# A global-context block that streams 16 samples: transfers of 2 MB, one half of the channels by 4096 columns, in place of 1 MB

**Profiler page.** How to read it: one execution, slowest core, us unless ns; L and a number is a source line. 1 busy time by engine, 2 the same in 40 slices (tenths; PEclk the granted TensorE clock), 3 DMA queues, 4 the chain that set the end, 5 groups by cost and what they waited for, 6 DMA issues and landing times.

```text
span 1326.4 us, 9951 instructions
## 1 busy us (share of the span) xinstructions
PE 991.7 (75%) x2204; PEld 410.7 (31%) x2204; DVE 939.5 (71%) x1701; ACT 831.1 (63%) x1025; POOL 0.7 (0%) x6
## 2 busy tenths in 40 slices
PE   9988877778777787777777768786777777778730
PEld 4433323323232232322223223232323333323210
DVE  5979776777677776677777767677676667777770
ACT  2368665766667576575766647666576566766661
POOL 0000000000000000000000000000000000000000
PEclk9989899998999999899999999989999899999975
DMA  9969999999999999999999999999999999999979
GB/s 355 408 212 414 417 418 421 420 420 419 420 421 421 420 421 420 411 419 421 408 420 411 421 411 394 420 411 420 410 418 420 383 420 408 419 420 411 420 305 388
DMA packets 140555, 537.68 MB, mean 405 GB/s; under 512 B 8913, under 2 KB 9169, under 8 KB 140497
## 3 DMA queue, kind: packets, MB, share of 16 engines
q1 hardware_dynamic: 74672, 285.23, 53.6%
q10 hardware_dynamic: 65824, 251.94, 46.6%
HBM read 268.70 MB, written 268.44 MB: 405 GB/s over the span
## 4 chain that ended last, share of the span: by engine, by line
DMA 55%; ACT 18%; PE 9%; DVE 8%; issue 5%; ACTq 2%; SPq 0%; DVEq 0%
DMA out_dram<-xs 36%; DMA xs<-in_x_dram 19%; ACT xs L245 12%; PE logits L191 8%; ACT exps L233 6%; DVE products L297 6%; DVE logits L290 2%; ACTq L250 2%; PE mapped L202 1%; ACT weights L239 0%; DVE weighted L310 0%; ACTq L231 0%; DVE context L322 0%; SPq L127 0%; ACTq L35 0%
## 5 line engine op out<-in xcount | busy, mean ns | idle before, releaser
L191 PE MATMUL logits<-xs,neg_w 128*128 128x512 f32 x2048 | 966.2, 621 | 239.4 <-DMA xs<-in_x_dram 237.4
L191 PEld LDWEIGHTS logits<-xs,neg_w 128*128 128x128 f32 x2048 | 385.6, 196 | 807.1 <-issue 770.0
L297 DVE SCALAR_TENSOR_TENSOR products<-xs,exps 128x1024 f32<-128x1024 f32 x512 | 605.0, 1220 | 12.5 <-issue 8.9
L245 ACT ACTIVATE xs<-xs,context 128x1024 f32<-128x1024 f32 x496 | 538.9, 1136 | 36.4 <-DVE context L322 36.4
L290 DVE TENSOR_SCALAR_CACHE_REDUCE logits<-logits,neg_b 128x1024 f32<-128x1024 f32 x256 | 330.6, 1291 | 307.0 <-PE logits L191 307.0
L233 ACT ACTIVATE exps<-logits,neg_max 128x1024 f32<-128x1024 f32 x256 | 285.3, 1114 | 366.0 <-DVE logits L290 311.3
L202 PE MATMUL mapped<-pooled,w2T 128*128 128x1 f32 x128 | 21.9, 292 | 48.4 <-DVE weighted L310 48.4
L233 ACT ACTIVATION_READ_ACCUMULATOR exps<-logits,neg_max 128x1 f32 x256 | 49.3, 193 | 0.0
L239 ACT ACTIVATE weights<-neg_max,neg_top 128x16 f32<-128x16 f32 x16 | 4.9, 308 | 62.7 <-DVE neg_top L305 62.7
L297 DVE DVE_READ_ACCUMULATOR products<-xs,exps 128x1 f32 x512 | 42.1, 82 | 0.0
L202 PEld LDWEIGHTS mapped<-pooled,w2T 128*128 128x128 f32 x128 | 21.0, 249 | 61.2 <-issue 61.2
(11 more groups left out here) (13 smaller groups left out, 4.9 us busy)
## 6 DMA issues: line engine op xcount, KB each, us to landing
xs<-in_x_dram SPq DMA_DIRECT2D x255, 1024.0 KB, 12.1
out_dram<-xs ACTq DMA_DIRECT2D x240, 1024.0 KB, 23.9
out_dram<-xs SPq DMA_DIRECT2D x16, 1024.0 KB, 14.8
xs<-in_x_dram SPq DMA_DIRECT2D x2, 512.0 KB, 6.2
xs<-in_L_conv_w_dram ACTq DMA_DIRECT2D x1, 256.0 KB, 3.3
w_cols<-in_L_conv_w_dram SPq DMA_DIRECT2D x1, 1.0 KB, 2.5
neg_b<-in_L_conv_b_dram SPq DMA_DIRECT2D x1, 0.5 KB, 3.2
b_cols<-in_L_conv_b_dram ACTq DMA_DIRECT2D x1, 1.0 KB, 2.9
```

The source lines that it names most:

```text
L191: last = nc.tensor.matmul(logits[:, buf, part], neg_w1[:, h, :], xs[:, slot(r, k), h, part], start=(h == 0), stop=(h == HALVES - 1))
L245: nc.scalar.activation(xs[:, slot(r, k), h, :], xs[:, slot(r, k), h, :], ACT.Identity, bias=context[:, r, h:h + 1], scale=1.0).then_inc(ch ...
L297: last = nc.vector.scalar_tensor_tensor(out=products[:, k % EXP_BUFS, h, :], in0=xs[:, slot(r, k), h, :], scalar=1.0, in1=exps[:, k % EXP_ ...
```

**Old kernel.**

- time, median of 3 runs: 1329.37 us (1328.8 to 1329.53)
- the profiled execution: its own time / its span: 1328.4 us / 1326.4 us
- busy: PE / DVE / ACT: 991.7 / 939.5 / 831.1 us (75% / 71% / 63%)
- moved by DMA over the span: 537.68 MB in 140555 packets, 405 GB/s on average
- one load of 1 MB, issue to landing (median): 12.1 us
- one store of 1 MB issued by ACT, issue to landing (median): 23.9 us
- PE idle ahead of the logits, waiting for loads: 237.4 us

**Reference program.**

```python
def _L0_conv_ref(x, w1, b1, w2, b2):
    n, c, h, w = x.shape
    xf = x.reshape(n, c, h * w)
    logits = jnp.einsum('ncs,c->ns', xf, w1) + b1
    attn = jax.nn.softmax(logits, axis=-1)
    pooled = jnp.einsum('ncs,ns->nc', xf, attn)
    ctx = jnp.einsum('oc,nc->no', w2, pooled) + b2
    return x + ctx[:, :, None, None]
```

**Modification.** A transfer ("move") now takes one half of the channels by 4096 columns, 128 runs of 16 KB, 2 MB; a sample has 8 moves per direction in place of 16 transfers. The ring has 6 slots of 4096 columns by two halves, 12 places of 2 MB, the same 24 MB. Chunks of the computation stay at 1024 columns: PE waits for the two moves of a block of four chunks ahead of its first chunk. The additions are one instruction per move, over 4096 columns, and ACT places one addition and one store ahead of every second exponential. At the start the first chunk is still loaded by itself, in two pieces, and the rest of its block in two loads of 1.5 MB. In the last sample ACT adds to the moves of half 0 and DVE to those of half 1.

```diff
     HALVES = C // P
     CHUNK = 1024
     CHUNKS = H * W // CHUNK
-    SLOTS = 24
+    WIDE = 4 * CHUNK
+    PER = WIDE // CHUNK
+    MOVES = HALVES * (H * W // WIDE)
+    SLOTS = 6
+    PLACES = SLOTS * HALVES
+    STEPS = H * W // CHUNK // MOVES
     BANK = 512
     LOGIT_BUFS = 3
     EXP_BUFS = 2
     ROUND = 3
     WARM_UPS = 12
     DONE = 16
-    TOTAL = SAMPLES * CHUNKS
+    TOTAL = SAMPLES * MOVES
     LAST = SAMPLES - 1
-    assert (ROUND * CHUNKS) % SLOTS == 0 and (ROUND * CHUNKS) % LOGIT_BUFS == 0
+    assert CHUNKS % MOVES == 0 and (ROUND * MOVES) % PLACES == 0 and (ROUND * CHUNKS) % LOGIT_BUFS == 0
     assert CHUNKS % EXP_BUFS == 0 and LAST % ROUND == 0
 
     x_v = x.rearrange("n (h p) a b -> p n h (a b)", p=P)
...
         def sem(name):
             return ctx.enter_context(nc.semaphore(name))
 
-        xs = sb("xs", [P, SLOTS, HALVES, CHUNK])
+        xs = sb("xs", [P, SLOTS, HALVES, WIDE])
         exps = sb("exps", [P, EXP_BUFS, CHUNK])
         products = sb("products", [P, EXP_BUFS, HALVES, CHUNK])
         w1_cols = sb("w1_cols", [P, HALVES])
...
         context = sb("context", [P, ROUND, HALVES])
 
         w2_rows = xs[:, SLOTS - 1, 0, 0:HALVES * C].rearrange("p (h c) -> p h c", h=HALVES)
-        identity = xs[:, SLOTS - 1, 1, 0:P]
+        identity = xs[:, SLOTS - 1, 0, HALVES * C:HALVES * C + P]
 
         logits = ctx.enter_context(nc.psum_tensor("logits", [P, LOGIT_BUFS, CHUNK], F32))
         transposed = ctx.enter_context(nc.psum_tensor("transposed", [P, HALVES, C], F32))
         mapped = ctx.enter_context(nc.psum_tensor("mapped", [P, BANK], F32))
 
         first_bank_loaded = sem("first_bank_loaded")
+        second_bank_loaded = sem("second_bank_loaded")
         w1_loaded = sem("w1_loaded")
         b1_loaded = sem("b1_loaded")
         w2_loaded = sem("w2_loaded")
...
         b1_negated = sem("b1_negated")
         w2_transposed = sem("w2_transposed")
         w2_copied = sem("w2_copied")
-        chunk_loaded = [sem(f"chunk_loaded{k}") for k in range(CHUNKS)]
-        chunk_stored = [sem(f"chunk_stored{k}") for k in range(CHUNKS)]
+        move_loaded = [sem(f"move_loaded{t}") for t in range(MOVES)]
+        move_stored = [sem(f"move_stored{t}") for t in range(MOVES)]
         logits_ready = sem("logits_ready")
         min_ready = sem("min_ready")
         exp_ready = sem("exp_ready")
...
         mapped_ready = sem("mapped_ready")
         context_ready = sem("context_ready")
 
-        chunk_added = [sem(f"chunk_added{k}") for k in range(CHUNKS)]
+        move_added = [sem(f"move_added{t}") for t in range(MOVES)]
 
         block = ctx.enter_context(nc.Block())
 
-        def slot(r, k):
-
-            return (r * CHUNKS + k) % SLOTS
+        def place(r, t):
+
+            u = (r * MOVES + t) % PLACES
+            return xs[:, u // HALVES, u % HALVES, :]
+
+        def part_of(r, k, h, lo=0, hi=CHUNK):
+
+            at = k % PER * CHUNK
+            return xs[:, (r * MOVES // HALVES + k // PER) % SLOTS, h, at + lo:at + hi]
+
+        def columns(t):
+
+            return slice(t // HALVES * WIDE, (t // HALVES + 1) * WIDE)
 
         def wait(eng, semaphore, value):
 
...
                     sp.compute_val(value)
                 return value
 
-            def load(n, r, k, loads_before):
-
-                wait(sp, chunk_loaded[k], loads_before)
-                sp.dma_start(xs[:, slot(r, k)],
-                             x_v[:, bass.ds(n, 1), :, k * CHUNK:(k + 1) * CHUNK]).then_inc(chunk_loaded[k], DONE)
-
-            def loads_behind(n, r, end=CHUNKS):
+            def load(n, r, t, loads_before):
+
+                wait(sp, move_loaded[t], loads_before)
+                sp.dma_start(place(r, t),
+                             x_v[:, bass.ds(n, 1), t % HALVES, columns(t)]).then_inc(move_loaded[t], DONE)
+
+            def loads_behind(n, r, end=MOVES):
 
                 for m in range(3):
                     work_out((n + m) * (C * H * W) * 4)
                 dma_ends = [work_out((n + m) * DONE) for m in range(3)]
-                for k in range(end):
-                    sp.wait_ge(chunk_stored[k], dma_ends[1])
-                    up, q = divmod(k + SLOTS, CHUNKS)
+                for t in range(end):
+                    sp.wait_ge(move_stored[t], dma_ends[1])
+                    up, q = divmod(t + PLACES, MOVES)
                     load(n + up, (r + up) % ROUND, q, dma_ends[up])
 
             with nc.allow_non_contiguous_dma(reason="256 weights and 128 times a bias"):
...
                 sp.dma_start(neg_b1[:, :], b1.to_broadcast([P, 1])).then_inc(b1_loaded, DONE)
 
             sp.dma_start(xs[:, 0, :, 0:BANK], x_v[:, 0, :, 0:BANK]).then_inc(first_bank_loaded, DONE)
-            sp.dma_start(xs[:, 0, :, BANK:CHUNK], x_v[:, 0, :, BANK:CHUNK]).then_inc(chunk_loaded[0], DONE)
-            for c in range(1, SLOTS):
-                if c == SLOTS - 1:
+            sp.dma_start(xs[:, 0, :, BANK:CHUNK], x_v[:, 0, :, BANK:CHUNK]).then_inc(second_bank_loaded, DONE)
+            for h in range(HALVES):
+                sp.dma_start(xs[:, 0, h, CHUNK:WIDE], x_v[:, 0, h, CHUNK:WIDE]).then_inc(move_loaded[h], DONE)
+            for u in range(HALVES, PLACES):
+                if u == PLACES - HALVES:
                     sp.wait_ge(w2_transposed, HALVES * HALVES)
-                load(c // CHUNKS, c // CHUNKS, c % CHUNKS, c // CHUNKS * DONE)
+                load(u // MOVES, u // MOVES, u % MOVES, u // MOVES * DONE)
             loads_behind(0, 0)
             with sp.Fori(0, LAST // ROUND - 1) as i:
                 for j in range(ROUND):
                     loads_behind(i * ROUND + (1 + j), (1 + j) % ROUND)
             for n in range(LAST - ROUND + 1, LAST):
-                loads_behind(n, n % ROUND, end=min(CHUNKS, TOTAL - SLOTS - n * CHUNKS))
-            for k in range(CHUNKS):
-                sp.wait_ge(chunk_added[k], SAMPLES * HALVES)
-                sp.dma_start(out_v[:, LAST, :, k * CHUNK:(k + 1) * CHUNK],
-                             xs[:, slot(LAST % ROUND, k)]).then_inc(chunk_stored[k], DONE)
-            for k in range(CHUNKS):
-                sp.wait_ge(chunk_stored[k], DONE * SAMPLES)
+                loads_behind(n, n % ROUND, end=min(MOVES, TOTAL - PLACES - n * MOVES))
+            for t in range(MOVES):
+                sp.wait_ge(move_added[t], SAMPLES)
+                sp.dma_start(out_v[:, LAST, t % HALVES, columns(t)],
+                             place(LAST % ROUND, t)).then_inc(move_stored[t], DONE)
+            for t in range(MOVES):
+                sp.wait_ge(move_stored[t], DONE * SAMPLES)
 
         @block.gpsimd
         def _(pool):
...
                                             w2_rows[:, oh, ch * P:(ch + 1) * P], identity).then_inc(w2_transposed, 1)
 
             def chunk_logits(n, r, k):
-                if k > 0 or not isinstance(n, int):
-                    pe.wait_ge(chunk_loaded[k], DONE * (n + 1))
+                start = k < 2 and isinstance(n, int)
+                if k % PER == 0 and not start:
+                    for h in range(HALVES):
+                        pe.wait_ge(move_loaded[k // PER * HALVES + h], DONE * (n + 1))
                 buf = (r * CHUNKS + k) % LOGIT_BUFS
                 wait(pe, exp_ready, CHUNKS * n + k + 1 - LOGIT_BUFS)
                 for b in range(CHUNK // BANK):
-                    if k == 0 and isinstance(n, int):
-                        pe.wait_ge(first_bank_loaded if b == 0 else chunk_loaded[0], DONE)
+                    if k == 0 and start:
+                        pe.wait_ge(first_bank_loaded if b == 0 else second_bank_loaded, DONE)
                     part = slice(b * BANK, (b + 1) * BANK)
                     for h in range(HALVES):
-                        last = nc.tensor.matmul(logits[:, buf, part], neg_w1[:, h, :], xs[:, slot(r, k), h, part],
+                        if k == 1 and start and b == 0:
+                            pe.wait_ge(move_loaded[h], DONE)
+                        last = nc.tensor.matmul(logits[:, buf, part], neg_w1[:, h, :],
+                                                part_of(r, k, h, part.start, part.stop),
                                                 start=(h == 0), stop=(h == HALVES - 1))
                 last.then_inc(logits_ready, 1)
 
...
                 nc.scalar.activation(weights[:, r, :], neg_max[:, r, :], ACT.Exp, bias=neg_top[:, r:r + 1],
                                      scale=-1.0).then_inc(weights_ready, 1)
 
-            def add_context(n, r, k, halves=HALVES):
+            def add_context(n, r, t):
                 act.wait_ge(context_ready, n + 1)
-                for h in range(halves):
-                    nc.scalar.activation(xs[:, slot(r, k), h, :], xs[:, slot(r, k), h, :], ACT.Identity,
-                                         bias=context[:, r, h:h + 1], scale=1.0).then_inc(chunk_added[k], 1)
-
-            def store(n, r, k):
-                act.wait_ge(chunk_added[k], (n + 1) * HALVES)
```

(32 more changed lines are left out.)

**Effect.** Slower: a run takes 4.2% more time than it did.

The changed kernel takes 1384.82 us (median of 4 runs, 1380.69 to 1392.2) against 1329.45 us before (median of 4): the ratio is 1.0417, 95% interval 1.0368 to 1.0467. It is about 55 us slower, above the range that was forecast. The profiled execution took 1380.69 us, with a span of 1378.6 us.

The account below looks back on a forecast made before the run. The prediction took the DMA engines to bound the kernel. To 1329.4 us it added 10 us at the end, 3 at the start and 1 for partial holes: about 1343 us, between 1320 and 1370 us.

Parts of the forecast that it names:

- So a sample of 32 MB should keep its 80 us: Middle: the bytes stay the same, so each sample of 32 MB was to take 80 us as before.
- the 8 MB of stores and 8 MB of loads beside it, some 40 us, should cover the roughly 29 us up to the next store: Middle: the context comes some 11 us later after its sample's last load, but other transfers were to hide the wait.
- 1 us in all for partial holes: Whole run: 1 us added for times when the DMA engines are partly idle.
- 3.7 us for a chunk of logits: PE: each chunk of logits was taken at 3.7 us, from 3.71 us measured before at the end.
- The end: Behind the last load: 14 us more from three chunks and a longer addition, counted as 10 us because some overlaps stores.
- The three more chunks: End: four chunks stand behind the last load, three more than before at 3.7 us each, 11 us.
- The longer addition: End: the first addition was to grow from 1.14 to about 4.4 us, 3 us more.
- The start: Start: chunk 1 needs 4 MB in place of 2, so the first store comes about 3 us later.
- No row says whether 16 KB runs move faster: Transfers: no gain was counted for 16 KB runs over 4 KB ones.
- The way to a faster kernel: Middle: longer runs lift the rate by 2%, some 24 us of 1190, ending about 1319 us; faster by over 0.2%: 0.16.
- A hole of 2 to 3 us at every sample, 1375 us: Every sample: a worse outcome with a 2 to 3 us hole each, 1375 us in all; no chance of its own.

**Why the prediction was wrong.**

**The outcome and its main cause.** The change made the kernel 4.2% slower (1384.82 us against 1329.45), because the ring of 24 MB now turns in steps of 4 MB and has too little lead to keep the DMA engines fed: a place must be stored, loaded, computed on and stored again in one closed round. In the changed kernel the chain of waits (the work that ended last, followed back from release to release) goes 21 times in a row through that round, between stores that start at 89.8 and 971.6 us: 42.0 us on average. In a round the kernel moves on by 4 moves of 2.097 MB in each direction, 16.8 MB in all: 400 GB/s, which is what the middle of the run shows (399 between 100 and 1200 us). The DMA engines could have done it in 39 us at the 430 GB/s that they reach with this very transfer where nothing is missing.

The holes lie where a sample begins. Of the four stores of that round three are issued early, and the fourth, the first of the next sample, waits for a context, and the context for a whole 4 MB block and the mapping behind it (issues at 384.0, 391.0, 399.0 and then 423.1 us). So 26 of the 28 stretches of 4 us in which the DMA engines were under 0.9 busy lie within 13 us of a context; the missing busy time in the 28 is 34 us, where the kernel before has no such stretch. The rounds in between hold a pause of ACT that is about as long, but with four stores issued ahead of it they leave no such hole.

Before, a store freed the slot for a chunk ahead of whose exponential ACT had the eighth store behind it, so the first store that had to wait for that chunk was the ninth: the chain shows 44.9 us (stores at 408.9 and 453.7) for 9 chunks, 18.9 MB, 421 GB/s, and its stores spent most of 23.9 us queued behind others. Without that queue the round would be much shorter. By an estimate from the rows below, with 10.4 us for a store of 1 MB (the median with only the stores put back to 1 MB), 12.9 for the load and 8.7 from its landing to the next store, it is 32 us, or 590 GB/s if nothing else held it up. The round had slack, and the DMA engines set the pace. This count of the round is worked out from the order of the program; the measured rounds and rates agree with it.

Here are three store-and-load pairs of the changed kernel's chain:

```profile
216.85 10.85 DMA out_dram<-xs
...
227.85 13.22 DMA xs<-in_x_dram
...
259.15 12.52 DMA out_dram<-xs
...
271.84 13.91 DMA xs<-in_x_dram
...
301.96 9.91 DMA out_dram<-xs
...
312.02 13.15 DMA xs<-in_x_dram
```

And this is the same of the kernel before:

```profile
408.86 23.10 DMA out_dram<-xs
...
432.11 12.94 DMA xs<-in_x_dram
445.05 0.12 issue
445.17 3.71 PE logits L191 x8
...
453.72 23.92 DMA out_dram<-xs
```

What the runs bear out of this: with 2 MB transfers of both halves by 2048 columns the kernel needs only steps of 2 MB, a round is 5 transfers in each direction (21.0 MB in 50 us between the stores at 606.1 and 656.2 us, of which a queued store takes 22), and it took 1317.75 us, 0.990 of before. With only the loads back at 1 MB, but freed in steps of 4 MB, it took 1378.11 us (1.034). With only the stores back at 1 MB, and loads that wait for four of them, 1452.83 us (1.093); there the DMA engines also moved less while busy (404 GB/s against 424 in stretches with a share of 0.99 or more), so not all of that loss is the ring's. With the transfers untouched and the second store of each block moved ahead of two exponentials, 1356.23 us (1.020): half of the loss. In the other half two waits are left, and no run parts them: ACT's two additions in a row made DVE wait 233.1 us for exponentials, and the first store of a sample still stood behind the mapping. With the mapping alone put ahead of the logits the kernel took 1373.25 us (1.030). Both orders together weren't tried.

**Step by step.**

- "So a sample of 32 MB should keep its 80 us": wrong, and here lies the error of size. A sample took about 84 us. From the first store to the last landing load it took 37.5 us more where the prediction had allowed 1 us.
- The step that failed is "the 8 MB of stores and 8 MB of loads beside it, some 40 us, should cover the roughly 29 us up to the next store". It counted those 16 MB as if they were free to run at any time. They are not: each load waits for a store, and each store for logits of a later load. At the start of a sample only three stores and the three loads that they release, 12.6 MB or 29 us at 430 GB/s, had been issued when ACT had no further store to issue, and the round that they had to cover took 9 to 13 us for the store, 13 to 17 for the load, 5 to 6 for the logits behind it and 10 to 12 for what stands up to the next store of the chain (four rounds between 216.9 and 384.0 us, 41.8 us on average). That is no slack against the 40 us of the prediction. The term "1 us in all for partial holes" came to 37.5.
- The same step passed over PE's order. The mapping of a sample stands behind chunk 0 of the next, which now waits for 4 MB; DVE's wait for it rose from 21.2 to 104.1 us. With the mapping put ahead the kernel took 1373.25 us, 1.2 of the 4.2 points less, although PE then waited 133.4 us for the weighted sums.
- It also took 3.7 us for a chunk of logits. In the middle the first chunk behind a wait for a load took mostly 5.2 to 6.7 us. One such wait: PE stood idle from 444 to 456 us, its granted clock was 0.5, the lower level of 1.2 GHz, between 448 and 460 us, 0.81 in the next 4 us and 1.00 in the 4 us behind them. The Trainium skill states in Perfetto Trace Analysis, Matmul Optimizations, that power follows use and matmuls should run back to back; the trace agrees, with these clocks. What it costs the kernel isn't settled: with extra matmuls in the wait it took 1389.85 us, but those were late ahead of chunk 0.
- The end: right in size, 10.5 us more behind the last load, 10 forecast, but not in all its terms. The three more chunks made all of it: the last context came 23.2 us behind the last load in place of 12.5. The longer addition (3.70 us against 1.14) cost nothing in sum, as the time from that context to the end stayed at 45 us; the stores of the tail ran at 430 GB/s against 405.
- The start: nearly right, 4.2 us more up to the first store, 3 forecast.
- "No row says whether 16 KB runs move faster": the runs say they do. Loads alone ran at 428 GB/s against 409, and the stores of the tail at 430 against 405. The Trainium skill, Perfetto Trace Analysis, DMA Optimizations, says that larger transfers use the memory better and gives examples up to 8 KB; the loads of this case at 4, 8 and 16 KB, 409, 421 and 427 GB/s, agree.
- The way to a faster kernel, by a better rate in the middle, was real, though not for this grain: with 8 KB runs and steps of 2 MB the middle ran at 420 GB/s against 416, and the kernel took 1317.75 us.
- "A hole of 2 to 3 us at every sample, 1375 us" was named as the worse outcome and is what happened, in place and in size: the holes stand where a sample begins, and 37.5 us over 15 samples is 2.5 us each. But it was given a price and no mechanism, so the size is in part luck, and the range ended at 1370 us, below it.

**What to carry to other kernels.**

When a ring of buffers is filled and emptied in place, follow one slot around: store, load, compute, until the store that lets the next refill start. Add its times, each transfer with the time that it takes when nothing is queued ahead of it, and divide the bytes by which the kernel moves on in that round by the sum. If that isn't clearly above the DMA rate, a coarser step of the ring can open holes, even where every engine idles for a quarter of the time. Look then for the point at which the issuing engine has fewest stores out, here the start of a sample. The issue-to-landing time of the stores was a sign of the slack in this case: 23.9 and 19.8 us in the two kernels without holes, although the first moved only 1 MB at a time, and 13.3 us in the one with them. Size of transfer and step of the ring are separate choices: here the larger transfer paid in the shape that holds everything that a piece of the computation needs, both halves by 2048 columns.

**What was unexpected of the hardware.**

The length of the contiguous run matters beyond 4 KB. With loads alone (26 to 56 us) the rates were 409, 421 and 427 GB/s for runs of 4, 8 and 16 KB; with stores alone, 405, 420 and 430. The runs of 4 KB were in transfers of 1 MB and the others in transfers of 2 MB, so the first step may owe something to the size of the transfer; the second doesn't. ACT's addition over 4096 columns took 3.70 us against four of 1.14 us, 4.54 us, and over 2048 columns 1.99 us: about 0.28 us saved for each instruction that is not issued.
